# Graph convolution over eight batches: scores and masked rows kept in PSUM, sums over time respread

## Chip, cores and metric

One core of one Trainium2 chip runs the program. Its engines are TensorE (PE in the profile; PEld is its weight load), VectorE (DVE), ScalarE (ACT) and GpSimd (POOL); SyncE (SP) issues transfers. The metric is device time in microseconds (us).

## What is computed

For each of B=8 batches, x has C=128 channels, N=512 nodes and T=64 times. All data are fp32. Cut to what matters:

```python
xw = einsum('bcnt,dc->bdnt', x, W_w) + W_b
h = transpose(xw, (0, 3, 2, 1)).sum(axis=1)            # sum over time: [b, n, c]
e = h @ a_vec[:c] + transpose(h @ a_vec[c:], (0, 2, 1))
adj1 = softmax(relu(einsum('btnc,mc->bnm', x_in, memory) * scale))
adj2 = softmax(relu(einsum('bnc,bmc->bnm', h, h) * scale))
adj_f = stack([adj1, adj2], -1) @ fc_w[0] + fc_b[0]
adj_w = softmax(e * cw + adj_f * cwa)
adj = adj_w where among the int(0.8 n) largest of its row, else 0
xh = einsum('bcnt,bnm->bcmt', xw, adj)                 # then theta, conv_w, conv_b
out = (...) * emb + x
```

## The kernel before

The channel products are folded into one 128x128 matrix P, so per time step the work is: x times the batch's 512x512 matrix adj, then P. fp32 operands are split into a high and a low part of a faster matmul type; high-high, high-low and low-high products are added.

**Main loop.** 256 steps g, 32 per batch b, each with two time steps s. TensorE runs node(g, 0), node(g, 1) (12 matmuls each, L337 to L339, into ps_y) and channel_mix(g-2) (6 matmuls, L361 to L363, into ps_out). GpSimd makes x's low part (L520) and adds x to the result (L530), ScalarE makes high parts (L473, L486) and the output's bias (L479), DVE makes y's low part in split_y (L678) and scales the output in scale_out (L685). DVE's step is scale_out(g-3), split_y(g-1), then its side work. TensorE's mix of a step waits until scale_out has emptied ps_out.

**Side work.** A batch is also 64 units u, two per step; each engine calls side(b, u) twice per step. On TensorE the even unit's side stands between node(g, 0) and node(g, 1), the odd unit's behind the mix. The side work prepares adj of the next batch, in four tiles i of 128 rows. Lists of units (MAKE, SEARCH, SPREAD, MASK, and MAKE_1 and so on for batch 1) say when. A tile that is made at unit m goes: scores on TensorE into ps_adj's two banks (m), Relu on ScalarE into the SBUF tile work (m+1), row maxima on DVE (m+2, score_max, L580), first_term on DVE (m+3, L594), Exp on ScalarE (m+3), coefficients on DVE (m+4), the second half scaled on ScalarE (m+5), attention on DVE (m+6: L600 and L601), logits on GpSimd (m+7, L510), row maximum (m+8), Exp (m+9), reciprocal (m+10), normalise (m+11, L439, into prob). Tiles 0 and 1 of a batch are made in the last units of the batch two before, tiles 2 and 3 in the batch before; those of batch 1 all in batch 0.

Then DVE searches the 103 smallest values of each row in 13 rounds (L621, L630), each over two tiles, spread over SPREAD units from SEARCH; at MASK it writes the masked row (apply_mask, L634), ScalarE takes its high part (L445), and two units later DVE its low part (low_adj, L638). TensorE's first node of a batch waits for these low parts.

**Sums over time.** h of a batch r needs 32 chunk sums (add_time, L568) on DVE, each of one 512 KB chunk that SP loads into one of five slots of stage. For r from 2 on they are done in batch r-2, at units 11*j//8, that is 0 to 42; SP's queue issues a refill two units after each sum, between the loads of x and the stores of the output. project_h (unit 45, L278) and project_wh (unit 47, L290 to L292) use ps_adj too, as does sum_bias (unit 0).

All engines run in program order with semaphores; work has three slots, ps_adj is one pair of banks.

Of the kernel before, what the change touches and what calls it, by code (L numbers as in the profile page):

```python
# [8 lines left out]
ALU = mybir.AluOpType  # L9
# [5 lines left out]
NT = N // P  # L15
# [22 lines left out]
MAKE = [49, 52, 10, 16]  # L38
SEARCH = [0, 0, 30, 30]
SPREAD = [30, 30, 30, 30]  # L40
MASK = [31, 32, 60, 61]

MAKE_1 = [5, 8, 22, 26]
SEARCH_1 = [20, 20, 38, 38]
SPREAD_1 = [18, 18, 20, 20]
MASK_1 = [38, 39, 59, 60]
# [3 lines left out]

def making(b, u, offset):

    tiles = [(b + 2, i) for i in (0, 1) if b + 2 != 1 and MAKE[i] + offset == u]
    if b + 1 == 1:
        tiles += [(1, i) for i in range(NT) if MAKE_1[i] + offset == u]
    else:
        tiles += [(b + 1, i) for i in (2, 3) if MAKE[i] + offset == u]
    return [(a, i) for a, i in tiles if 0 <= a < B]


def searching(b, u):
    start, spread = (SEARCH_1, SPREAD_1) if b + 1 == 1 else (SEARCH, SPREAD)
    if not 0 <= b + 1 < B:
        return []
    return [(b + 1, i, n) for i in range(NT) for n in range(ROUNDS) if start[i] + n * spread[i] // ROUNDS == u]
# [11 lines left out]
def chunks_at(u):  # L77
    return [j for j in range(CHUNKS) if 11 * j // 8 == u]


def refills_at(u):
    return [j for j in range(CHUNKS) if 11 * j // 8 + 2 == u]


def build(nc, x, xt, x_time, w_nat, w_t, w_b, theta_t, conv_t, conv_b, mem_t, a_vec, cw, cwa, fc, emb, out):

    with ExitStack() as ctx:
# [111 lines left out]

        def sums_done(r):  # L200

            return CHUNKS * (r + 1 if r == 0 else r)
# [4 lines left out]
        def _(sp):  # L207
# [42 lines left out]
            for u in range(UNITS):  # L250
                for j in refills_at(u):
                    load_chunk(CHUNKS + j + STAGE)
            load_xt(3)
            for g in range(STEPS + 3):
                load_xt(g + 4)
                if g < STEPS:
                    for u in (2 * (g % PAIRS), 2 * (g % PAIRS) + 1):
                        for j in refills_at(u):
                            load_chunk((g // PAIRS + 2) * CHUNKS + j + STAGE)
# [6 lines left out]
        def _(pe):  # L266
# [8 lines left out]
            def project_h(r):  # L275
                pe.wait_ge(summed, sums_done(r))
                pe.wait_ge(relu_done, r * NT)
# [9 lines left out]
            def project_wh(r):  # L287
                pe.wait_ge(h_sb, r + 1)
                banks = wh_banks(r)
# [5 lines left out]
            def scores(a, i):  # L295
# [7 lines left out]
                if i > 0:  # L303
                    pe.wait_ge(relu_done, a * NT + i)
# [3 lines left out]
                for k, other in enumerate((mem_split, h_split)):  # L308
                    nc.tensor.matmul(ps_adj[:, k, :], h_split[:, 0, tile], other[:, 0, :], start=True, stop=False)
                    nc.tensor.matmul(ps_adj[:, k, :], h_split[:, 0, tile], other[:, 1, :], start=False, stop=False)  # L310
                    last = nc.tensor.matmul(ps_adj[:, k, :], h_split[:, 1, tile], other[:, 0, :], start=False, stop=True)
                last.then_inc(s_done, 1)

            def side(b, u):
                r = b + 2
                if r < B:
                    if r == 1:
                        for j in refills_at(u):
# [23 lines left out]
            def sum_bias(b):  # L342
                if b == 0:
                    pe.wait_ge(relu_done, NT)
                    pe.wait_ge(erow_ready, 2)
                else:
                    pe.wait_ge(relu_done, (b + 1) * NT + 2 if b + 1 < B else B * NT)
# [36 lines left out]
        def _(act):  # L384
# [31 lines left out]
            def relu(a, i):  # L416
                act.wait_ge(s_done, a * NT + i + 1)
                if i >= WB:
                    act.wait_ge(logit_sum, a * NT + i - WB + 1)
                nc.scalar.activation(work[:, i % WB, :, :].rearrange("p s m -> p (s m)"), ps_adj[:, :, :].rearrange("p s m -> p (s m)"), ACT.Relu, scale=SCALE).then_inc(relu_done, 1)  # L420

            def exps(a, i):
                act.wait_ge(sneg_ready, a * NT + i + 1)
                w = work[:, i % WB, :, :]
                nc.scalar.activation(w[:, 0, :], w[:, 0, :], ACT.Exp, bias=sneg[:, i, 0:1], accum_out=ssum[:, i, 0:1])
                nc.scalar.activation(w[:, 1, :], w[:, 1, :], ACT.Exp, bias=sneg[:, i, 1:2], accum_out=ssum[:, i, 1:2]).then_inc(exp_done, 1)
# [14 lines left out]
            def high_adj(a, i):  # L441
# [3 lines left out]
                nc.scalar.copy(adj_hi[:, a % 2, i, :], prob[:, i, :]).then_inc(ahi_ready, 1)  # L445
# [303 lines left out]
```

## Time and profile before

| | us |
|---|---|
| median of 3 runs (2040.6 to 2046.1) | 2041.31 |
| the profiled execution | 2040.88 |
| its span in the trace | 2039.1 |
| TensorE busy in the span | 1911.1 (94%) |
| DVE busy | 1722.2 (84%) |
| GpSimd busy | 1561.3 (77%) |
| ScalarE busy | 959.4 (47%) |

The profile is one execution. Busy time is the time in which an engine had an instruction under way; matmuls are pipelined and their ends modelled, so two matmuls that each show 389 ns start 227 ns apart. Idle time of an engine is listed with what released the instruction after it. Times in the rows count from the start of the span.

### The profile page before, as it was taken

How to read it: one execution, taken by the hardware profiler on the slowest of the kernel's cores; microseconds unless marked ns; L12 is line 12 of the kernel's file. 1: busy time of each engine (PE TensorE's matmuls, PEld its weight loads, DVE VectorE, ACT ScalarE, POOL GpSimd, SP SyncE). 2: the span in 40 equal slices, each digit the busy share in tenths (PEclk: the TensorE clock that was granted, in tenths of full speed). 3: DMA queues.
4: the chain of work that ended last, by engine and by line, in shares of the span. 5: the costliest groups of instructions: out<-in, count | busy, mean ns of one | idle time of the engine just before them, and what ended most of it. 6: DMA issues, size and time to landing. Idle time of an engine off the chain costs nothing.

```text
span 2039.1 us, 25479 instructions
## 1 busy us (share of the span) xinstructions
PE 1911.1 (94%) x8196; PEld 1544.1 (76%) x8196; DVE 1722.2 (84%) x2939; ACT 959.4 (47%) x1376; POOL 1561.3 (77%) x1316
## 2 busy tenths in 40 slices
PE   0949989999999999999999999999999999999997
PEld 0427867887788877887788877888778888888886
DVE  7796999999979999899989999799989787643333
ACT  0315544645455454545445554544546454444442
POOL 0105877888788888887888878888888888888886
PEclk9979999999999999999999999999999999999999
DMA  9847989799998999999998999999998889989996
GB/s 357 303 159 221 306 268 265 205 314 291 317 270 230 332 296 320 227 281 305 313 288 218 325 288 324 245 253 329 300 263 202 230 221 234 232 218 235 231 232 174
DMA packets 150082, 541.45 MB, mean 266 GB/s; under 512 B 17088, under 2 KB 17600, under 8 KB 149952
## 3 DMA queue, kind: packets, MB, share of 16 engines
q1 hardware_dynamic: 113088, 405.59, 57.3%
q0 software_dynamic: 36864, 134.23, 34.5%
q8 instruction: 68, 1.11, 0.2%
q14 instruction: 62, 0.51, 0.1%
HBM read 405.54 MB, written 134.22 MB: 265 GB/s over the span
## 4 chain that ended last, share of the span: by engine, by line
PE 57%; DVE 37%; issue 3%; DMA 2%; POOL 0%; ACT 0%; POOLq 0%; SPq 0%; DVEq 0%; ACTq 0%
PE ps_y L337 14%; PE ps_y L338 14%; PE ps_y L339 14%; DVE low L621 6%; DVE o_sb L685 6%; DVE y_lo L678 5%; DVE xs L568 5%; DVE rest L630 5%; PE ps_out L361 4%; PE ps_out L363 4%; PE ps_out L362 4%; DVE work L600 3%; DVE adj_lo L638 2%; DMA stage<-x_time_dram 2%; DVE prob L634 1%
## 5 line engine op out<-in xcount | busy, mean ns | idle before, releaser
L530 POOL TENSOR_TENSOR o_sb<-o_sb,x_nat 128x512 f32<-128x512 f32 x512 | 660.9, 1327 | 294.1 <-DVE o_sb L685 217.4
L337 PE MATMUL ps_y<-adj_hi,xt_hi 128*128 128x512 f32 x2048 | 804.6, 393 | 26.9 <-DVE adj_lo L638 26.9
L338 PE MATMUL ps_y<-adj_lo,xt_hi 128*128 128x512 f32 x2048 | 800.1, 391 | 0.0
L339 PE MATMUL ps_y<-adj_hi,xt_lo 128*128 128x512 f32 x2048 | 799.8, 391 | 0.0
L520 POOL TENSOR_TENSOR xt_lo<-xt_in,xt_hi 128x512 fp32r<-128x512 f32 x512 | 680.8, 1367 | 75.5 <-ACT xt_hi L473 75.5
L685 DVE TENSOR_TENSOR o_sb<-ps_out,emb_sb 128x512 f32<-128x512 f32 x512 | 330.6, 687 | 267.0 <-PE ps_out L363 266.8
L486 ACT CAST y_hi<-ps_y 128x512 fp32r<-128x512 f32 x512 | 292.5, 584 | 479.0 <-PE ps_y L339 478.6
L337 PEld LDWEIGHTS ps_y<-adj_hi,xt_hi 128*128 128x128 f32 x2048 | 387.1, 189 | 112.3 <-DVE adj_lo L638 30.2
L338 PEld LDWEIGHTS ps_y<-adj_lo,xt_hi 128*128 128x128 f32 x2048 | 386.9, 189 | 81.6 <-issue 1.4
L339 PEld LDWEIGHTS ps_y<-adj_hi,xt_lo 128*128 128x128 f32 x2048 | 386.3, 189 | 81.0
L678 DVE TENSOR_TENSOR y_lo<-ps_y,y_hi 128x512 fp32r<-128x512 f32 x512 | 328.0, 683 | 7.6 <-ACT y_hi L486 7.6
L479 ACT COPY x_nat<-bias_e 128x1024 f32<-128x1024 f32 x256 | 269.6, 1053 | 119.2 <-POOL o_sb L530 73.7
L568 DVE TENSOR_REDUCE xs<-stage 128x16 f32<-128x1024 f32 x224 | 269.8, 1214 | 12.0 <-DMA stage<-x_time_dram 10.4
L473 ACT CAST xt_hi<-xt_in 128x1024 fp32r<-128x1024 f32 x256 | 268.4, 1049 | 0.0
L630 DVE MATCH_REPLACE8 rest<-low,rest 128x512 f32<-128x512 f32 x384 | 257.7, 682 | 0.0
L621 DVE MAX8 low<-rest 128x8 f32<-128x512 f32 x384 | 247.6, 685 | 0.7
L361 PE MATMUL ps_out<-y_hi,p_split 128*128 128x512 f32 x512 | 202.9, 396 | 34.1 <-DVE o_sb L685 33.9
L524 POOL DMA_DIRECT2D x_nat<-x_dram x256 | 229.3, 896 | 0.0
L363 PE MATMUL ps_out<-y_lo,p_split 128*128 128x512 f32 x512 | 201.9, 394 | 0.0
L362 PE MATMUL ps_out<-y_hi,p_split 128*128 128x512 f32 x512 | 201.7, 394 | 0.0
L361 PEld LDWEIGHTS ps_out<-y_hi,p_split 128*128 128x128 f32 x512 | 97.0, 189 | 62.7 <-issue 41.6
L510 POOL TENSOR_TENSOR prob<-prob,work 128x512 f32<-128x512 f32 x32 | 43.0, 1344 | 104.9 <-DVE work L601 104.9
(89 smaller groups left out, 1116.8 us busy)
## 6 DMA issues: line engine op xcount, KB each, us to landing
xt_in<-xt_dram SPq DMA_DIRECT2D x256, 512.0 KB, 4.7
x_nat<-x_dram POOLq DMA_DIRECT2D x256, 512.0 KB, 7.9
out_dram<-o_sb SPq DMA_DIRECT2D x256, 512.0 KB, 5.1
stage<-x_time_dram SPq DMA_DIRECT2D x224, 512.0 KB, 8.2
stage<-x_dram SPq DMA_DIRECT2D x32, 512.0 KB, 4.4
cw_sb<-cw_dram SPq DMA_DIRECT2D x1, 1024.0 KB, 8.1
cwa_sb<-cwa_dram SPq DMA_DIRECT2D x1, 1024.0 KB, 10.3
memT_sb<-mem_t_dram SPq DMA_DIRECT2D x1, 256.0 KB, 5.6
```

The source lines that it names most:

```text
L337: nc.tensor.matmul(o, xt_hi[:, g % XS, s, i, :], hi, start=i == 0, stop=False)
L338: nc.tensor.matmul(o, xt_hi[:, g % XS, s, i, :], lo, start=False, stop=False)
L339: last = nc.tensor.matmul(o, xt_lo[:, g % XS, s, i, :], hi, start=False, stop=i == NT - 1)
L361: nc.tensor.matmul(o, p_split[:, 0, :], y_hi[:, g % YB, s, :], start=True, stop=False)
L486: nc.scalar.copy(y_hi[:, g % YB, s, :], ps_y[g % YP][:, s, :]).then_inc(yh_ready, 1)
L520: nc.gpsimd.tensor_tensor(xt_lo[:, g % XS, s, :, :], xt_in[:, g % XT, s, :, :], xt_hi[:, g % XS, s, :, :], ALU.subtract).then_inc(xl_ready, 1)
L530: nc.gpsimd.tensor_tensor(o_sb[:, g % OB, s, :], o_sb[:, g % OB, s, :], x_nat[:, g % XN, s, :], ALU.add).then_inc(row_done, 1)
L568: V.tensor_reduce(xs[:, j * CN:(j + 1) * CN], stage[:, c % STAGE, :, :], AX.X, ALU.add).then_inc(summed, 1)
L621: found = step(V.max(low8[:, i, :], values))
L630: replaced[a, i, n] = step(V.match_replace(rest[:, i, :], low8[:, i, :], values, MARK))
L678: V.tensor_tensor(y_lo[:, g % YB, s, :], ps_y[g % YP][:, s, :], y_hi[:, g % YB, s, :], ALU.subtract).then_inc(yl_ready, 1)
L685: V.tensor_tensor(o_sb[:, g % OB, s, :], ps_out[:, s, :], emb_sb[:, :], ALU.mult).then_inc(scaled_ready, 1)
```

## The change

The Relu'd scores and the first Exp stay in PSUM (score_banks: ps_adj, and ps_y's first pair for tiles 1 and 3 of batch 0); the second Exp goes from PSUM to work. score_max and attention read them there, attention's first product is written there. apply_mask writes its row to a bank of ps_adj (masked_bank), and high and low parts are taken from there. As ps_adj is held longer, TensorE's waits move: the scores of a tile wait for attention of the tile before (attn_ready) in place of its Relu, sum_bias waits for Exp, project_h for attention and two low parts, apply_mask for attention. The lists of units change. The chunk sums of r from 3 on run at every second unit from unit 46 of batch r-3 to unit 44 of batch r-2 (sum_at); those of r=2 stay. SP's refills follow two units behind.

The diff, without context (... stands for what is left out):

```diff
-MAKE = [49, 52, 10, 16]
-SEARCH = [0, 0, 30, 30]
-SPREAD = [30, 30, 30, 30]
+MAKE = [49, 55, 10, 16]
+SEARCH = [3, 3, 31, 31]
+SPREAD = [28, 28, 29, 29]
-MAKE_1 = [5, 8, 22, 26]
-SEARCH_1 = [20, 20, 38, 38]
-SPREAD_1 = [18, 18, 20, 20]
-MASK_1 = [38, 39, 59, 60]
+MAKE_0 = [49, 52, 10, 16]
+SEARCH_0 = [0, 0, 30, 30]
+SPREAD_0 = [30, 30, 30, 30]
+MAKE_1 = [4, 10, 22, 28]
+SEARCH_1 = [22, 22, 40, 40]
+SPREAD_1 = [16, 16, 19, 19]
+MASK_1 = [38, 39, 60, 61]
+def make_at(a, i):
+    if a == 1:
+        return MAKE_1[i]
+    return (a - (2 if i < 2 else 1)) * UNITS + (MAKE_0 if a == 0 else MAKE)[i]
 def making(b, u, offset):
-    tiles = [(b + 2, i) for i in (0, 1) if b + 2 != 1 and MAKE[i] + offset == u]
-    if b + 1 == 1:
-        tiles += [(1, i) for i in range(NT) if MAKE_1[i] + offset == u]
-    else:
-        tiles += [(b + 1, i) for i in (2, 3) if MAKE[i] + offset == u]
-    return [(a, i) for a, i in tiles if 0 <= a < B]
+    return [(a, i) for a in range(b, b + 3) for i in range(NT)
+            if 0 <= a < B and make_at(a, i) + offset == b * UNITS + u]
 def searching(b, u):
-    start, spread = (SEARCH_1, SPREAD_1) if b + 1 == 1 else (SEARCH, SPREAD)
-    if not 0 <= b + 1 < B:
+    a = b + 1
+    if not 0 <= a < B:
-    return [(b + 1, i, n) for i in range(NT) for n in range(ROUNDS) if start[i] + n * spread[i] // ROUNDS == u]
+    start = SEARCH_0 if a == 0 else SEARCH_1 if a == 1 else SEARCH
+    spread = SPREAD_0 if a == 0 else SPREAD_1 if a == 1 else SPREAD
+    return [(a, i, n) for i in range(NT) for n in range(ROUNDS) if start[i] + n * spread[i] // ROUNDS == u]
 def masking(b, u, offset):
...
-def chunks_at(u):
-    return [j for j in range(CHUNKS) if 11 * j // 8 == u]
-def refills_at(u):
+def sum_at(r, j):
+    return 11 * j // 8 if r == 2 else (r - 3) * UNITS + PROJECT_H + 1 + 2 * j
+SUM_AT = {}
+for r in range(2, B):
+    for j in range(CHUNKS):
+        SUM_AT.setdefault(sum_at(r, j), []).append((r, j))
+def chunks_at(b, u):
+    return SUM_AT.get(b * UNITS + u, []) if b >= 0 else []
+def refills_at(b, u):
+    return SUM_AT.get(b * UNITS + u - 2, []) if b >= 0 else []
+def folds_at(u):
...
         def wh_banks(r):
+        def score_banks(a, i):
+            return ps_y[0] if a == 0 and i % 2 == 1 else ps_adj
+        def masked_bank(i):
+            return ps_adj[:, (0, 1, 1, 0)[i], :]
         def sums_done(r):
...
-                for j in refills_at(u):
+                for j in folds_at(u):
-                        for j in refills_at(u):
-                            load_chunk((g // PAIRS + 2) * CHUNKS + j + STAGE)
+                        for r, j in refills_at(g // PAIRS, u):
+                            load_chunk(r * CHUNKS + j + STAGE)
...
             def project_h(r):
-                pe.wait_ge(relu_done, r * NT)
+                if r > 0:
+                    pe.wait_ge(attn_ready, r * NT)
+                    pe.wait_ge(alo_ready, (r - 1) * NT + 2)
             def fold_time(j):
...
             def project_wh(r):
+                if r == 1:
+                    pe.wait_ge(attn_ready, NT)
+                    pe.wait_ge(alo_ready, 2)
...
-                if i > 0:
-                    pe.wait_ge(relu_done, a * NT + i)
+                if a == 0 and i >= 2:
+                    pe.wait_ge(attn_ready, i - 1)
+                if a > 0:
+                    pe.wait_ge(attn_ready, a * NT + i)
-                    nc.tensor.matmul(ps_adj[:, k, :], h_split[:, 0, tile], other[:, 0, :], start=True, stop=False)
-                    nc.tensor.matmul(ps_adj[:, k, :], h_split[:, 0, tile], other[:, 1, :], start=False, stop=False)
-                    last = nc.tensor.matmul(ps_adj[:, k, :], h_split[:, 1, tile], other[:, 0, :], start=False, stop=True)
+                    o = score_banks(a, i)[:, k, :]
+                    nc.tensor.matmul(o, h_split[:, 0, tile], other[:, 0, :], start=True, stop=False)
+                    nc.tensor.matmul(o, h_split[:, 0, tile], other[:, 1, :], start=False, stop=False)
+                    last = nc.tensor.matmul(o, h_split[:, 1, tile], other[:, 0, :], start=False, stop=True)
             def side(b, u):
-                        for j in refills_at(u):
+                        for j in folds_at(u):
...
             def sum_bias(b):
-                    pe.wait_ge(relu_done, NT)
+                    pe.wait_ge(exp_done, NT)
-                    pe.wait_ge(relu_done, (b + 1) * NT + 2 if b + 1 < B else B * NT)
+                    pe.wait_ge(exp_done, (b + 1) * NT + 2 if b + 1 < B else B * NT)
...
             def relu(a, i):
+                banks = score_banks(a, i)[:, :, :].rearrange("p s m -> p (s m)")
+                nc.scalar.activation(banks, banks, ACT.Relu, scale=SCALE).then_inc(relu_done, 1)
+            def exps(a, i):
+                act.wait_ge(sneg_ready, a * NT + i + 1)
+                banks = score_banks(a, i)
-                nc.scalar.activation(work[:, i % WB, :, :].rearrange("p s m -> p (s m)"), ps_adj[:, :, :].rearrange("p s m -> p (s m)"), ACT.Relu, scale=SCALE).then_inc(relu_done, 1)
-            def exps(a, i):
-                act.wait_ge(sneg_ready, a * NT + i + 1)
-                w = work[:, i % WB, :, :]
-                nc.scalar.activation(w[:, 0, :], w[:, 0, :], ACT.Exp, bias=sneg[:, i, 0:1], accum_out=ssum[:, i, 0:1])
-                nc.scalar.activation(w[:, 1, :], w[:, 1, :], ACT.Exp, bias=sneg[:, i, 1:2], accum_out=ssum[:, i, 1:2]).then_inc(exp_done, 1)
+                nc.scalar.activation(banks[:, 0, :], banks[:, 0, :], ACT.Exp, bias=sneg[:, i, 0:1], accum_out=ssum[:, i, 0:1])
+                nc.scalar.activation(work[:, i % WB, 1, :], banks[:, 1, :], ACT.Exp, bias=sneg[:, i, 1:2], accum_out=ssum[:, i, 1:2]).then_inc(exp_done, 1)
             def scale_second(a, i):
...
-                nc.scalar.copy(adj_hi[:, a % 2, i, :], prob[:, i, :]).then_inc(ahi_ready, 1)
+                nc.scalar.copy(adj_hi[:, a % 2, i, :], masked_bank(i)).then_inc(ahi_ready, 1)
             def side(b, u):
...
             def score_max(a, i):
-                V.tensor_reduce(sneg[:, i, :], work[:, i % WB, :, :], AX.X, ALU.max, negate=True).then_inc(sneg_ready, 1)
+                V.tensor_reduce(sneg[:, i, :], score_banks(a, i)[:, :, :], AX.X, ALU.max, negate=True).then_inc(sneg_ready, 1)
             def coefficients(a, i):
...
             def attention(a, i):
-                w0, w1 = work[:, i % WB, 0, :], work[:, i % WB, 1, :]
+                first, second = score_banks(a, i)[:, 0, :], work[:, i % WB, 1, :]
-                after(step(V.scalar_tensor_tensor(w0, w0, coef[:, i, 0:1], w1, ALU.mult, ALU.add)))
-                V.tensor_tensor(w0, w0, cwa_sb[:, i, :], ALU.mult).then_inc(attn_ready, 1)
+                after(step(V.scalar_tensor_tensor(first, first, coef[:, i, 0:1], second, ALU.mult, ALU.add)))
+                V.tensor_tensor(work[:, i % WB, 0, :], first, cwa_sb[:, i, :], ALU.mult).then_inc(attn_ready, 1)
             def row_max(a, i):
...
             def apply_mask(a, i):
+                dve.wait_ge(attn_ready, (a + 1) * NT + i - 1 if i >= 2 and 2 <= a + 1 < B else (a + 1) * NT)
-                V.scalar_tensor_tensor(prob[:, i, :], rest[:, i, :], MARK, prob[:, i, :], ALU.is_gt, ALU.mult).then_inc(masked, 1)
+                if a == 0 and i == 2:
+                    dve.wait_ge(erow_ready, 2)
+                V.scalar_tensor_tensor(masked_bank(i), rest[:, i, :], MARK, prob[:, i, :], ALU.is_gt, ALU.mult).then_inc(masked, 1)
             def low_adj(a, i):
-                V.tensor_tensor(adj_lo[:, a % 2, i, :], prob[:, i, :], adj_hi[:, a % 2, i, :], ALU.subtract).then_inc(alo_ready, 1)
+                V.tensor_tensor(adj_lo[:, a % 2, i, :], masked_bank(i), adj_hi[:, a % 2, i, :], ALU.subtract).then_inc(alo_ready, 1)
             def make_bias(b):
...
+                for a, j in chunks_at(b, u):
+                    add_time(a, j)
-                if 1 < r < B:
-                    for j in chunks_at(u):
-                        add_time(r, j)
```

## Rows read from the trace of the kernel before

**Rows 1.** The page's busy time, share of the span and instructions by engine.
```profile
PE 1911.1 (94%) x8196; PEld 1544.1 (76%) x8196; DVE 1722.2 (84%) x2939; ACT 959.4 (47%) x1376; POOL 1561.3 (77%) x1316
```

**Rows 2.** The list of waits: who waited for whom: us in total, times, longest.
```profile
PE ps_out L361 <- DVE o_sb L685: 33.9, 20, 3.8
...
PE ps_y L337 <- DVE adj_lo L638: 26.9, 7, 24.9
...
DVE xs L568 <- DMA stage<-x_time_dram: 10.4, 3, 4.9
```

**Rows 3.** Windows from:to, length, busy us, TensorE's clock, DMA share, GB/s.
```profile
155.80:402.80 247.00, 236.01 (x1003) 193.11 (x1004) 226.53 (x384) 126.82 (x188) 186.60 (x157) 0.96 0.87 256
402.80:1344.40 941.60, 921.89 (x4033) 755.27 (x4032) 887.26 (x1484) 477.56 (x685) 783.75 (x658) 1.00 0.98 286
1344.40:1579.90 235.50, 231.26 (x1010) 189.50 (x1009) 222.46 (x372) 119.55 (x172) 195.93 (x165) 0.99 0.95 275
1579.90:1805.00 225.10, 224.87 (x992) 185.89 (x991) 172.58 (x323) 109.88 (x152) 195.46 (x165) 1.00 0.90 229
```

**Rows 4.** Timeline of TensorE, first matmuls of two steps: start, length, line.
```profile
655.73 0.39 PE L337 MATMUL ps_y<-adj_hi,xt_hi 128*128 128x512 f32 x1
...
662.53 0.39 PE L337 MATMUL ps_y<-adj_hi,xt_hi 128*128 128x512 f32 x1
```

**Rows 5.** Groups by line and shape: count, busy us, mean ns, idle before.
```profile
L685 DVE TENSOR_TENSOR o_sb<-ps_out,emb_sb 128x512 f32<-128x512 f32 x512 | 330.6, 687 | 267.0 <-PE ps_out L363 266.8
...
L600 DVE SCALAR_TENSOR_TENSOR work<-work,coef 128x512 f32<-128x512 f32 x32 | 70.6, 2205 | 0.6 <-ACT work L431 0.6
L638 DVE TENSOR_TENSOR adj_lo<-prob,adj_hi 128x512 fp32r<-128x512 f32 x32 | 62.1, 1956 | 0.1
...
L634 DVE SCALAR_TENSOR_TENSOR prob<-rest,prob 128x512 f32<-128x512 f32 x32 | 45.5, 1438 | 0.0
...
L601 DVE TENSOR_TENSOR work<-work,cwa_sb 128x512 f32<-128x512 f32 x32 | 28.0, 876 | 1.1
...
L278 PE MATMUL ps_adj<-xs,wT_sb 128*128 128x512 f32 x14 | 8.2, 669 | 34.3 <-DVE pb_split L693 34.3
...
L292 PE MATMUL ps_adj<-a_sb,hT 128*128 128x1 f32 x56 | 7.4, 253 | 0.0
...
L644 DVE SCALAR_TENSOR_TENSOR bias_e<-ps_adj,cb_sb,emb_sb 128x512 f32<-128x512 f32 x8 | 6.0, 745 | 1.4 <-PE ps_adj L352 1.4
```

**Rows 6.** Timeline of all engines at L600's place in batch 1, GpSimd beside DVE.
```profile
620.26 2.76 POOL L530 TENSOR_TENSOR o_sb<-o_sb,x_nat 128x512 f32<-128x512 f32 x2
...
621.15 4.92 DVE L600 SCALAR_TENSOR_TENSOR work<-work,coef 128x512 f32<-128x512 f32 x1
...
622.76 2.75 POOL L520 TENSOR_TENSOR xt_lo<-xt_in,xt_hi 128x512 fp32r<-128x512 f32 x2
```

**Rows 7.** Timeline of DVE in batch 0, a stretch without idle time.
```profile
257.88 0.18 DVE L584 RECIPROCAL coef<-ssum 128x2 f32<-128x2 f32 x1
...
258.35 2.33 DVE L568 TENSOR_REDUCE xs<-stage 128x16 f32<-128x1024 f32 x2
260.60 1.28 DVE L685 TENSOR_TENSOR o_sb<-ps_out,emb_sb 128x512 f32<-128x512 f32 x2
...
262.99 1.28 DVE L621 MAX8 low<-rest 128x8 f32<-128x512 f32 x2
...
265.50 1.21 DVE L580 TENSOR_REDUCE sneg<-work 128x2 f32<-128x1024 f32 x1
266.62 0.74 DVE L600 SCALAR_TENSOR_TENSOR work<-work,coef 128x512 f32<-128x512 f32 x1
267.40 0.69 DVE L601 TENSOR_TENSOR work<-work,cwa_sb 128x512 f32<-128x512 f32 x1
```

**Rows 8.** Timeline of DVE in the step of 655.73: first search behind the split.
```profile
657.73 1.28 DVE L621 MAX8 low<-rest 128x8 f32<-128x512 f32 x2
```

**Rows 9.** The list of waits, from 155 to 402 us, TensorE.
```profile
PE ps_out L361 <- DVE o_sb L685: 11.0, 3, 3.8
```

## Prediction

> **What bounds the kernel now.** I read the shares of the engines first [rows 1]: TensorE is busy 94% of the span and VectorE (DVE) 84%, so idle time of TensorE counts, and DVE is near enough to cause it. The list of waits says that it does [rows 2]: TensorE waited 33.9 us for DVE to empty ps_out (L685), and 26.9 us for the low parts (L638). Of the latter, 24.9 us is one wait, the longest; it ends at 155.8 us, where batch 0 begins in earnest. What precedes it is the search for batch 0, and the change leaves that in its order. Next come windows by batch [rows 3]: batch 0, batches 1 to 4 together, batch 5, batch 6. A batch of TensorE work without a wait is 32 steps of 6.80 us (two successive steps start at 655.73 and 662.53, [rows 4]), or 217.6 us; twelve matmuls of the bias and 24 of the scores at 0.227 us add 8.2 us; project_h and project_wh are two wide matmuls like L278 and four short ones like L292, about 2.5 us [rows 5]: 228.3 us, call it **228.5**. Batches 1 to 4 take 941.6 us, 235.4 each, and batch 5 235.5; batch 0 takes 247.0. So about 34.6 us lie above the floor in batches 1 to 5 and 18.5 us in batch 0; batch 6 has next to nothing. This is all there is to win.
>
> **Why DVE is late.** By line [rows 5], DVE's products and low parts vary in cost: L600 has a mean of 2205 ns, L638 1956 ns, L634 1438 ns, L601 876 ns, while L685 and L644 of the same size take 687 and 745 ns. The slow ones read two tensors from SBUF, the steady ones one from PSUM. The timeline shows the cause [rows 6]: L600 starts at 621.15 and ends at 626.07, beside four GpSimd additions that ran from 620.26 to 625.5 without a break; where GpSimd rests it takes 0.74 us [rows 7]. So a product of two SBUF tensors waits until GpSimd's run ends.
>
> **The change, part by part.**
>
> *Operands in PSUM.* L600, L601 and L638 each have one PSUM input afterwards. At 0.75, 0.69 and 0.69 us, the 32 of each give back 47, 6 and 40 us of DVE time, 93 us in all, some 13 us per batch. This is DVE's time, not the span's: it pays where TensorE waits for DVE, at most down to 228.5 us per batch. What no row shows is DVE writing to PSUM. The nearest rows are reads from it, equal to SBUF's within 0.06 us; I take no extra, and between -0.05 and +0.1 us for each of the eight such writes per batch, that is -0.4 to +0.8 us of DVE time. ScalarE's Relu and one Exp now write PSUM in place; that engine is busy half the time [rows 3], which covers it, and without that cover each 0.1 us would delay the chain to attention by as much.
>
> The Trainium skill ("VectorE: DVE Perf Modes", The TRN2 errata) gives a PSUM source 120 cycles of fixed cost against 58 for SBUF. As an estimate from that page, 65 ns on each of 16 moved instructions would be 1 us of DVE per batch and 0.1 us on each wait below; L644 in the rows shows no such difference from L600 unhindered.
>
> *The mask.* L634 still reads rest and prob from SBUF; only its output moves. Its 23 us above an unhindered 0.7 us I leave where they are; the other end is that they vanish, which gives DVE 3 us per batch more.
>
> The Trainium skill ("SBUF — State Buffer", Who interferes with whom) says that a DVE instruction with two SBUF inputs contends with a GpSimd read, by its inputs alone. By this the mask stays slow; no row has such an instruction with its output in PSUM.
>
> *The sums over time.* 32 reductions of 1.13 us (two from 258.35 to 260.60, [rows 7]) move from units 0 to 42, 1.45 per step, to every second unit, one per step. In batches 1 to 5 that takes 0.5 us per step out of the first two thirds of a batch. Their loads on SP's queue move with them, two units behind the sums as before, and stores and x loads queue behind them as before. DVE waited for a chunk three times in the span, 10.4 us [rows 2], so I cost the loads at nothing; if that cover went, a late sum would hold up the same queue of DVE by up to the longest of those waits, 4.9 us. Batch 0 is different: it keeps all 32 sums of r=2 and gets nine of r=3 besides.
>
> *The new wait.* The scores stay in ps_adj until DVE has read them, so TensorE's scores of tile 3 (unit 16) and tile 1 (unit 55) now wait for attention of the tile before, which DVE does **in the same unit**. Behind it in TensorE's queue stands the rest of the step, so every bit of it is span. I work out DVE's place from the prices in [rows 7]: 2.4 for a scale and a split (260.60 to 262.99), 2.5 for a round of search on two tiles, 1.1 for a maximum, 0.5 for coefficients, 0.7 for a first term (as L600), 1.5 for the two products of attention. Undelayed, DVE is free for unit work 2.0 us after TensorE's step begins (657.73 [rows 8] less 655.73). Units 12 and 13: 1.1 maximum, 1.1 sum, 0.7 first term, 2.5 search; DVE is done at 7.4, which is 0.6 in the next step. Units 14 and 15: 2.4 + 0.5 + 1.1 + 2.5, done at 7.1, or 0.3. Unit 16: 2.4 + 1.5 gives 4.2. TensorE asks after 12 matmuls, at 2.72, and waits 1.5, with 0.1 to hand over **1.6 us**. Unit 55 likewise: units 52 and 53 leave DVE at 0.0 to 0.7 (the first term may meet GpSimd), then 2.4 + 1.1 + 2.5 + 1.5 makes 7.5 to 8.2 against the end of the step at 6.8: 0.8 to 1.5, say **1.5 us**. Bounds for each: 0.6 us (no lag), and 4 us (a run of four additions ahead of it, [rows 6]). The other waits ask for things long done: project_h (unit 45) for low parts of unit 34, sum_bias (unit 0) for exponentials of unit 58, apply_mask for DVE's own earlier products; I cost them at nothing, since three units or more of DVE's order lie between.
>
> *Batch 0.* Here tile 3 of batch 1 (unit 28) waits in this way while DVE is overloaded. Units 22 and 23: 2.0 + 5.0 + 2.3 = 9.3, less 8.2 (a step with scores), leaves 1.1; units 24 and 25 add 2.4 + 5.0 + 1.1 + 1.8, less 6.8: 4.6; units 26 and 27 add 2.4 + 2.5 + 0.5 + 2.3, less 6.8: 5.5. In unit 28, 5.5 + 2.4 + 2.5 + 1.5 = 11.9 against 2.72: TensorE stands **9 us**. That isn't all loss, since DVE works on, and was the bound here already: TensorE waited 11.0 us for it in this batch, up to 3.8 us at once [rows 9], and the granted clock was 0.96 over the window, against 1.00 in batches 1 to 4 [rows 3]. So I count DVE's work behind unit 22. Contention removed: about 11 us (L600 and L638 there, of some 13 per batch). Nine more sums: +10. Two double rounds moved from units 20 and 21, where DVE had room, to behind unit 22: +5. DVE starved after TensorE's long waits (9 us at unit 28; at units 49 and 55 the same count gives 2 to 5): about +4. That is +8; DVE was idle for 20 us of this window [rows 3], mostly early, and some of it takes a little in: **+7 us**, between 0 and +14.
>
> **The sum.** Batches 1 to 4: 941.6 us become 4 times 231.6 (228.5 + 1.6 + 1.5), 926.4, so -15.2. Batch 5 makes no tile at unit 55: 235.5 becomes 230.1, -5.4. Batch 6 has the wait at unit 16: +0.9 with a lighter DVE. Batch 0: +7. In all -12.7 from the profiled execution's 2040.9 us (span 2039.1 and 1.8 around it), which lies 0.4 us below the median of 2041.3: 2028.2 or 2028.6, I write **2028.5**.
>
> **Rivals.**
> *Clean to the floor:* DVE reaches units 16 and 55 without lag (ten waits of 0.6 to 0.7 us) and batch 0 costs nothing: 34.6 less 6.6 is 28 us, 2013. For it: 13 us per batch given back to DVE. Against: the count at unit 28.
> *Slower, by the wait for attention:* the scores stand behind DVE's queue. If the first term or the mask meets a long GpSimd run, DVE comes late by 3.5 us and each wait is some 4.5 us: a batch is 237.5, and with +10 in batch 0 the time is 2041 + 10 + 10 = 2061. It decides from waits of 2.7 us each, a lag of 2 us (34.6 less 7, over ten waits). Against it: the loads of units 12 to 15 and 52 to 55 fill a step and no more.
> *Won and lost again:* batch 0 at +14 and waits of 2 us, 34.6 - 14 - 20: 2041, or 2038 with one of the two milder.
> *It doesn't do what it says:* PSUM operands wait for GpSimd too. Then all the contention stays, and the new waits and batch 0 come on top: about 2062. Eight L644 and 512 L685 speak against it [rows 5].
>
> **How the numbers follow.** A change under 0.3% (6 us) can't be told from none. Forecast, 2022 to 2035: 0.52; clean, below 2022: 0.18; won and lost, 2035 to 2047: 0.18; slower: 0.10 by attention and 0.02 by the port. That is faster 0.70, same 0.18, slower 0.12. The range leaves out about a tenth on each side: 2013 to 2044.
>
> **What would show it.** L600, L601 and L638 near 0.7 us each and L634 still above 1 us; the waits of L361 for L685 gone from batches 1 to 5; in their place scores (L309 of before) waiting for attention's second product once at unit 16 and once at unit 55, 1 to 2 us each; one wait of about 9 us at unit 28 of batch 0; windows of some 231.5 us for batches 1 to 4, and of 250 to 260 for batch 0. The sum is wrong if batch 0 swallows the rest, or if the waits for attention are above 2.7 us.

## Result and profile after

The changed kernel has a median of 2031.48 us (12 runs, 2026.8 to 2037.2) beside 2040.88 us for the kernel before (12 runs, 2039.0 to 2046.1): a ratio of 0.9953 [0.994, 0.9967], faster by 9.4 us. The forecast was 2028.5. The profiled execution of after took 2029.0 us, 11.9 less than that of before, with a span of 2027.2. Below, lines are those of the changed kernel; L638, L639, L675, L679, L725 are L600, L601, L634, L638, L685 of before, and on TensorE L324, L346, L374, L398 are the first matmul of project_wh (L290), the scores (L309), the first node matmul (L337) and the mix (L361); L659 and L718 are the search (L621) and split_y (L678).

The page's shares of engines, after, answer to [rows 1]:

```profile
PE 1904.3 (94%) x8196; PEld 1541.0 (76%) x8196; DVE 1631.9 (81%) x2939; ACT 959.2 (47%) x1376; POOL 1554.2 (77%) x1316
```

DVE does the same 2939 instructions in 90 us less. The windows of batch 0, batches 1 to 4, batch 5 and batch 6, after (columns as in [rows 3]):

```profile
156.60:412.40 255.80, 236.59 (x1003) 192.17 (x1004) 224.01 (x389) 125.63 (x186) 185.52 (x156) 0.96 0.89 265
412.40:1338.00 925.60, 916.38 (x4033) 753.71 (x4032) 831.33 (x1488) 477.62 (x685) 780.35 (x659) 1.00 0.99 291
1338.00:1568.20 230.20, 228.86 (x1010) 188.57 (x1009) 198.15 (x363) 119.18 (x172) 195.30 (x166) 1.00 0.94 266
1568.20:1792.20 224.00, 223.35 (x986) 184.68 (x985) 163.52 (x320) 109.77 (x154) 192.15 (x163) 1.00 0.89 226
```

Batches 1 to 4 lost 16.0 us and batch 5 lost 5.3; batch 0 gained 8.8 and the stretch ahead of it 0.8. The groups by line and shape (count, busy us, mean ns, idle before), after, answer to [rows 5]:

```profile
L675 DVE SCALAR_TENSOR_TENSOR ps_adj<-rest,prob 128x512 f32<-128x512 f32 x32 | 41.2, 1293 | 0.2
L638 DVE SCALAR_TENSOR_TENSOR ps_adj<-ps_adj,coef,work 128x512 f32<-128x512 f32 x30 | 22.5, 751 | 0.0
L679 DVE TENSOR_TENSOR adj_lo<-ps_adj,adj_hi 128x512 fp32r<-128x512 f32 x32 | 21.6, 681 | 0.1
L639 DVE TENSOR_TENSOR work<-ps_adj,cwa_sb 128x512 f32<-128x512 f32 x30 | 20.7, 692 | 1.0
```

The three lines with a PSUM operand now take a steady 0.7 us: 2205 became 751, 1956 became 681, 876 became 692 ns. The mask still reads two SBUF tensors; its mean is nearly twice the 0.68 us of its shortest one.

From the list of waits of TensorE, after (us in total, times, longest), four lines of the whole span; the last line is the only one of batches 1 to 5:

```profile
PE ps_adj L346 <- DVE work L639: 23.5, 13, 8.9
PE ps_y L374 <- DVE adj_lo L679: 21.6, 1, 21.6
...
PE ps_adj L324 <- DVE adj_lo L679: 6.7, 1, 6.7
PE ps_out L398 <- DVE o_sb L725: 6.0, 4, 3.9
...
PE ps_adj L346 <- DVE work L639: 10.6, 9, 1.4
```

The same list of before for batches 1 to 5 (402.8 to 1579.9 us):

```profile
PE ps_out L361 <- DVE o_sb L685: 21.9, 15, 2.3
PE ps_y L337 <- DVE adj_lo L638: 1.8, 5, 0.9
```

So 23.7 us of waiting for emptied banks and low parts went, and 10.6 us of scores waiting for attention came: nine waits, five at unit 16 and four at unit 55. That is 13.1 of the 21.3 us that batches 1 to 5 lost. The other 8 stand as busy time of TensorE (921.9 became 916.4, 231.3 became 228.9): a matmul's record of 0.39 us overlaps the next one's start by 0.16 when nothing waits, so the lists show every wait too short. Counted from start to start, where two matmuls of batches 1 to 5 stand over 0.24 us apart, the time above 0.227 us fell from 39.8 to 18.7 us, nearly all that was gained: 29.3 became 12.0 ahead of the first node matmul, the mix and the scores, and the rest of the fall is at the matmuls behind them. The timelines of DVE and TensorE, after, at unit 16 of batch 1 and at unit 28 of batch 0 show how (start, length; in brackets the idle time ahead and its releaser):

```profile
472.44 1.28 DVE L718 TENSOR_TENSOR y_lo<-ps_y,y_hi 128x512 fp32r<-128x512 f32 x2
473.64 0.75 DVE L638 SCALAR_TENSOR_TENSOR ps_adj<-ps_adj,coef,work 128x512 f32<-128x512 f32 x1
474.42 0.69 DVE L639 TENSOR_TENSOR work<-ps_adj,cwa_sb 128x512 f32<-128x512 f32 x1
...
475.17 0.50 PE L346 MATMUL ps_adj<-mem_split,h_split 128*128 128x512 f32 x1 [1.34 <-DVE work L639]
...
264.29 1.28 DVE L718 TENSOR_TENSOR y_lo<-ps_y,y_hi 128x512 fp32r<-128x512 f32 x2
265.49 1.28 DVE L659 MAX8 low<-rest 128x8 f32<-128x512 f32 x2
...
267.99 0.76 DVE L638 SCALAR_TENSOR_TENSOR ps_adj<-ps_adj,coef,work 128x512 f32<-128x512 f32 x1
268.78 0.69 DVE L639 TENSOR_TENSOR work<-ps_adj,cwa_sb 128x512 f32<-128x512 f32 x1
...
269.53 0.79 PE L346 MATMUL ps_adj<-mem_split,h_split 128*128 128x512 f32 x1 [8.86 <-DVE work L639]
```

TensorE's scores start right behind the second product. At unit 16 only the step's own scale and split stand ahead of that product; at unit 28 a round of search does besides, on a DVE that was already late.

### The profile page after: what moved, and what is told of

It is laid out like the page before. It is cut to its first block, busy times and chain, and to the rows that moved or that the text cites. A ratio compares the mean times of both kernels' runs of the same rounds, so it can differ in the third digit from the quotient of the medians.

```text
span 2027.2 us, 25518 instructions
## 1 busy us (share of the span) xinstructions
PE 1904.3 (94%) x8196; PEld 1541.0 (76%) x8196; DVE 1631.9 (81%) x2939; ACT 959.2 (47%) x1376; POOL 1554.2 (77%) x1316
## 4 chain that ended last, share of the span: by engine, by line
PE 78%; DVE 18%; DMA 2%; issue 1%; POOL 0%; ACT 0%; POOLq 0%; SPq 0%; DVEq 0%; ACTq 0%
PE ps_y L374 20%; PE ps_y L375 20%; PE ps_y L376 20%; PE ps_out L400 5%; PE ps_out L398 5%; PE ps_out L399 5%; DVE low L659 4%; DVE rest L668 4%; DVE xs L606 2%; DVE y_lo L718 2%; DVE o_sb L725 2%; DMA stage<-x_time_dram 2%; PE ps_adj L346 1%; PE ps_adj L347 1%; PE ps_adj L348 1%
## 5 line engine op out<-in xcount | busy, mean ns | idle before, releaser
L374 PE MATMUL ps_y<-adj_hi,xt_hi 128*128 128x512 f32 x2048 | 802.7, 392 | 21.6 <-DVE adj_lo L679 21.6
L558 POOL TENSOR_TENSOR xt_lo<-xt_in,xt_hi 128x512 fp32r<-128x512 f32 x512 | 666.0, 1333 | 80.7 <-ACT xt_hi L511 80.7
L725 DVE TENSOR_TENSOR o_sb<-ps_out,emb_sb 128x512 f32<-128x512 f32 x512 | 331.1, 688 | 338.8 <-PE ps_out L400 338.4
L524 ACT CAST y_hi<-ps_y 128x512 fp32r<-128x512 f32 x512 | 297.0, 589 | 573.0 <-PE ps_y L376 572.9
L374 PEld LDWEIGHTS ps_y<-adj_hi,xt_hi 128*128 128x128 f32 x2048 | 386.2, 189 | 104.2 <-DVE adj_lo L679 22.5
L718 DVE TENSOR_TENSOR y_lo<-ps_y,y_hi 128x512 fp32r<-128x512 f32 x512 | 327.7, 682 | 7.5 <-ACT y_hi L524 7.3
L659 DVE MAX8 low<-rest 128x8 f32<-128x512 f32 x384 | 247.2, 683 | 0.7
L398 PE MATMUL ps_out<-y_hi,p_split 128*128 128x512 f32 x512 | 199.9, 390 | 6.1 <-DVE o_sb L725 6.0
L399 PE MATMUL ps_out<-y_hi,p_split 128*128 128x512 f32 x512 | 199.6, 390 | 0.0
L398 PEld LDWEIGHTS ps_out<-y_hi,p_split 128*128 128x128 f32 x512 | 96.2, 188 | 28.2 <-issue 7.1
```

Source lines behind the costliest of these rows:

```text
L374: nc.tensor.matmul(o, xt_hi[:, g % XS, s, i, :], hi, start=i == 0, stop=False)
L398: nc.tensor.matmul(o, p_split[:, 0, :], y_hi[:, g % YB, s, :], start=True, stop=False)
L558: nc.gpsimd.tensor_tensor(xt_lo[:, g % XS, s, :, :], xt_in[:, g % XT, s, :, :], xt_hi[:, g % XS, s, :, :], ALU.subtract).then_inc(xl_ready, 1)
L659: found = step(V.max(low8[:, i, :], values))
L718: V.tensor_tensor(y_lo[:, g % YB, s, :], ps_y[g % YP][:, s, :], y_hi[:, g % YB, s, :], ALU.subtract).then_inc(yl_ready, 1)
L725: V.tensor_tensor(o_sb[:, g % OB, s, :], ps_out[:, s, :], emb_sb[:, :], ALU.mult).then_inc(scaled_ready, 1)
```

## Experiments

Each run is compared with runs of the kernel before on the same chip. e1 to e4 share one set of runs of before (2039.4 us), e5 to e8 a second from the same chip (2039.4), e9 to e11 a third from another (2040.9). Line numbers are each kernel's own.

**The parts alone.** e1 is the kernel before with only the new plan of the sums.

```diff
-def chunks_at(u):
-    return [j for j in range(CHUNKS) if 11 * j // 8 == u]
+def sum_at(r, j):
+    return 11 * j // 8 if r == 2 else (r - 3) * UNITS + PROJECT_H + 1 + 2 * j
...
-                        for j in refills_at(u):
-                            load_chunk((g // PAIRS + 2) * CHUNKS + j + STAGE)
+                        for r, j in refills_at(g // PAIRS, u):
+                            load_chunk(r * CHUNKS + j + STAGE)
```

> The kernel before with the respread of the chunk sums alone (r from 3 on at every second unit); operands and lists of units as before. Theory (both parts are needed: the operands give DVE time, the respread puts it where TensorE would wait): DVE's products still wait for GpSimd (L600 near 2.2 us, L638 near 2.0 us), batches 1 to 4 stay at 233 to 235.5 us, with the waits moved from the middle of a batch to its end, where sums now lie beside masks and low parts; batch 0 gets nine sums and loses about 5 us; in all 2036 to 2043 us. Rival A (the respread alone makes the gain): batches 1 to 5 near 229 us with no new waits, about 2015 to 2025 us. Rival B (the operands alone make it): no gain, batch 0 loses 5 to 10 us: 2043 to 2050 us.

Measured: 2025.56 us (2021.0 to 2030.1), 0.9929 [0.9915, 0.9942]: a larger gain, 13.8 us, than the whole change makes. From its groups and its list of waits of TensorE, which counts the 24.7 us ahead of batch 0 (L616 is L600 of before, L650 is L634, L654 is L638, L353 is L337, L377 is L361):

```profile
L650 DVE SCALAR_TENSOR_TENSOR prob<-rest,prob 128x512 f32<-128x512 f32 x32 | 59.7, 1872 | 0.0
...
L616 DVE SCALAR_TENSOR_TENSOR work<-work,coef 128x512 f32<-128x512 f32 x32 | 44.8, 1401 | 0.6 <-ACT work L447 0.6
...
L654 DVE TENSOR_TENSOR adj_lo<-prob,adj_hi 128x512 fp32r<-128x512 f32 x32 | 42.0, 1320 | 0.1
```

```profile
PE ps_y L353 <- DVE adj_lo L654: 32.3, 10, 24.7
PE ps_out L377 <- DVE o_sb L700: 19.9, 15, 3.8
```

Nothing was moved to PSUM, yet the products fell from 2205 to 1401 ns and the low parts from 1956 to 1320, while the mask rose from 1438 to 1872: how often DVE meets GpSimd depends on where in the step it stands. The expectation that each part needs the other fell here. How much of the 13.8 us is the lighter step and how much the fewer meetings, this run doesn't separate.

e2 is the changed kernel with the sums of all batches where they were.

```diff
-    return 11 * j // 8 if r == 2 else (r - 3) * UNITS + PROJECT_H + 1 + 2 * j
+    return (r - 2) * UNITS + 11 * j // 8
```

> The changed kernel with all chunk sums back at units 0 to 42 (1.45 per step). Theory (both parts are needed): L600's successor stays at 0.75 us, but DVE comes to unit 16 with one more sum ahead of it, so the wait of scores for attention there grows from 1.5 to about 2.7 us, and behind it TensorE waits for ps_out again (about 2.5 us around unit 36); unit 55 has no wait; batches 1 to 5 at 233 to 237 us, batch 0 some 4 us shorter than in the changed kernel (its nine sums are gone): 2035 to 2050 us. Rival B (the operands alone make the gain): batches 1 to 5 at 231 us or less, batch 0 at 250: 2020 to 2027 us.

Measured: 2029.68 us (2027.3 to 2032.7), 0.9955 [0.9943, 0.9967], a gain of 9.7 us and better than expected. The waits of TensorE in batches 1 to 5:

```profile
PE ps_adj L346 <- DVE work L639: 12.3, 5, 2.5
PE ps_out L398 <- DVE o_sb L725: 4.1, 8, 0.7
```

The wait at unit 16 is 2.5 us with the denser sums, as expected, but those at unit 55 are gone, since no sum stands there. So the parts give 13.8 and 9.7 us, and together 9.4: the gains overlap, and something is lost besides.

**The waits for attention.** e3 moves tiles 2 and 3 of batch 1 forward, to where DVE is not yet late; e4 moves tile 3 of the later batches by one unit, behind attention instead of beside it.

```diff
-MAKE_1 = [4, 10, 22, 28]
+MAKE_1 = [4, 10, 16, 23]
```

> The changed kernel with tiles 2 and 3 of batch 1 made at units 16 and 23 in place of 22 and 28, so that scores of tile 3 stand behind the mix of a step and find attention done. Theory (batch 0 is bound by DVE's work, and the 9 us that TensorE stands at unit 28 is time that it would lose anyway): the 9 us wait vanishes, waits of TensorE for ps_out come back around units 26 to 38 with about the same sum (7 to 9 us), batch 0 stays within 3 us of the changed kernel's 255.8 us: 2028 to 2032 us. Rival C (the wait for attention is itself the loss in batch 0): batch 0 falls by 6 to 9 us to about 248: 2022 to 2025 us.

```diff
-MAKE = [49, 55, 10, 16]
+MAKE = [49, 55, 10, 17]
```

> The changed kernel with tile 3 of batches 2 to 7 made at unit 17 in place of 16: its scores stand behind the mix of the step, where attention of tile 2 has been done for some 2.5 us. Theory (each wait for attention is span where DVE is not the bound): the waits of 1.5 us at unit 16 (five batches) and 0.8 us in batch 6 vanish, nothing comes in their place; batches 1 to 4 at 229.7 us, batch 5 at 228.7: 8 us less than the changed kernel, about 2023 us. Rival D (DVE bounds these batches too, so what is saved at unit 16 is lost later): batches stay at 231 us, 2031 us.

e3: 2026.58 us (2025.0 to 2033.2), 0.9943 [0.9929, 0.9957]. Batch 0 takes 252.9 us against 255.8, and its list of waits of TensorE, without the first wait for low parts, begins:

```profile
PE ps_out L398 <- DVE o_sb L725: 10.3, 6, 3.2
PE ps_adj L346 <- DVE work L639: 4.1, 3, 2.8
```

The 9 us wait is gone and waits for the output come in its place (10.3 us, against 4.9 in the changed kernel): the long wait itself was worth some 2.9 us, by one profile of each. e4: 2019.24 us (2017.6 to 2022.6), 0.9906 [0.9893, 0.9919]; the waits at unit 16 are gone and 1.4 us for low parts is all that came. Batch 1 to 6 waits of TensorE for DVE in e4:

```profile
PE ps_adj L346 <- DVE work L639: 4.3, 4, 1.7
PE ps_y L374 <- DVE adj_lo L679: 1.4, 1, 1.4
```

By the profiles, batches 1 to 6 are 7.3 us shorter than in the changed kernel (1372.5 against 1379.8), for 8.3 us of waits taken away at unit 16. So in the steady batches such a wait is span, nearly to its full length. Another 2.0 us lie in batch 0, and 2.1 ahead of it, where this edit changes nothing: two profiles can differ by that much there, and the smaller differences of batch 0 named here are no surer than that.

**What holds the bank.** e5 is e1 with only the masked row in PSUM; the scores leave PSUM with their Relu, as before. e8 is the changed kernel again, on the same chip.

```diff
+        def masked_bank(i):
+            return ps_adj[:, (0, 1, 1, 0)[i], :]
...
-                nc.scalar.copy(adj_hi[:, a % 2, i, :], prob[:, i, :]).then_inc(ahi_ready, 1)
+                nc.scalar.copy(adj_hi[:, a % 2, i, :], masked_bank(i)).then_inc(ahi_ready, 1)
...
+                if r > 0:
+                    pe.wait_ge(alo_ready, (r - 1) * NT + 2)
```

> The respread of the sums with the masked row alone in PSUM (apply_mask writes to ps_adj, high and low part read it there); the scores leave PSUM with Relu as before the change, so no scores wait for attention. Theory (the PSUM operands give DVE time, and it is the waits for attention that take it back): L638's successor falls to 0.7 us, L600 stays near 2.2 us; the waits for low parts at a batch's start (0.9 to 2.7 us in the respread alone) shrink to under 0.5; batches 1 to 5 at 230 to 232 us, batch 0 at 247 to 249 us; 5 to 9 us less than the respread alone, about 2018 us. Rival (PSUM operands bring nothing once the sums are respread): 2024 to 2027 us.

> The changed kernel itself, beside the others on one chip, for a direct comparison with the respread alone (2025.6 us). If the PSUM operands with their new waits really take back a part of what the respread alone gives, it lies 3 to 8 us above 2025.6; if both are the same and the first comparison was another chip's, within 2 us of it.

e5: 2013.95 us (2013.6 to 2015.8), 0.9876 [0.9861, 0.989], a gain of 25.5. e8: 2032.47 (2028.3 to 2039.6), 0.9967 [0.9955, 0.9978]. So the scores in PSUM, with their waits and the lists of units made for them, **cost 18.5 us**, although they give DVE its products at 0.75 us. Windows of e5 for batch 0 and batches 1 to 4:

```profile
155.30:404.10 248.80, 236.14 (x1002) 192.95 (x1003) 229.76 (x393) 125.69 (x187) 185.79 (x156) 0.96 0.90 268
404.10:1324.20 920.10, 916.03 (x4034) 753.84 (x4033) 854.66 (x1480) 474.81 (x683) 784.34 (x657) 1.00 1.00 293
```

DVE in e5 is busier in batches 1 to 4 than that of the changed kernel (854.7 us against 831.3), and it is faster there all the same. Between the profiles of e5 and e8, batch 0 differs by 6.9 us, batches 1 to 5 by 7.8, the start by 1.6 and batch 6 by 1.0.

e7 puts the sums of r=3 back into batch 1, and e6 joins the edits of e3, e4 and e7.

```diff
-    return 11 * j // 8 if r == 2 else (r - 3) * UNITS + PROJECT_H + 1 + 2 * j
+    return (r - 2) * UNITS + 11 * j // 8 if r <= 3 else (r - 3) * UNITS + PROJECT_H + 1 + 2 * j
```

> The changed kernel with the sums of r=3 back in batch 1 at units 0 to 42, so that batch 0 has none of its nine; r from 4 on stay respread. Theory (with the waits for attention, the nine sums are what batch 0 can't take: they make DVE late at units 48 and 55): batch 0 falls from 255.8 to about 249 us, the waits of scores at units 49 and 55 there vanish, batch 1 rises by about 1 us to 232.7; 5 to 6 us less than the changed kernel. Rival (batch 0 loses by the 9 us wait at unit 28): batch 0 stays above 254 us, total as the changed kernel or 1 us more.

> The changed kernel with three edits at once: tile 3 at unit 17, tiles 2 and 3 of batch 1 at units 16 and 23, sums of r=3 back in batch 1. If their effects add (8 us measured for the first on one profile, 3 for the second, 6 expected of the third): batch 0 at 246 to 248 us, batches 1 to 5 at 228.5 to 231 us, about 2010 to 2014 us. If DVE's work bounds batch 0 whatever the order, 249 us and about 2014 us.

e7: 2028.98 us (2024.6 to 2031.0), 0.9943 [0.9931, 0.9955]. Batch 0 falls from e8's 255.7 to 248.8 us: the nine sums cost 7 us there. But batches 1 and 2 rise to 235.0 and 236.6 us, and the waits of TensorE in these two are

```profile
PE ps_adj L346 <- DVE work L639: 10.0, 4, 4.6
PE ps_out L398 <- DVE o_sb L725: 1.3, 2, 0.7
```

e6: 2019.9 us (2013.5 to 2021.0), 0.9895 [0.9882, 0.9908], where the sum of its parts, 2010 to 2014, was expected: batch 2 takes 236.8 us in it, with a wait of 5.25 us for attention at unit 55. What moving the sums gave back in batch 0, batches 1 and 2 lost again: they take 8.9 us more than in e4, above all by that wait.

**Which half, and which cure.** e11 repeats e5 on another chip. e10 is the changed kernel with the masked row back in SBUF: scores in PSUM, and sums. e9 is e5 with the scores of tiles 1 and 3 alone held in PSUM until attention: behind them no scores come for 14 units in batch 0 and for 22 or more later, while tiles 0 and 2, followed by another after 3 to 6, leave with the Relu. Of its edit against e5 the waits and attention are shown; Relu, maximum and Exp of those tiles follow.

> The respread with the masked row alone in PSUM once more, for a direct comparison with the two runs beside it: about 2014 us, batches 1 to 5 near 230 us.

```diff
-                nc.scalar.copy(adj_hi[:, a % 2, i, :], masked_bank(i)).then_inc(ahi_ready, 1)
+                nc.scalar.copy(adj_hi[:, a % 2, i, :], prob[:, i, :]).then_inc(ahi_ready, 1)
...
-                V.scalar_tensor_tensor(masked_bank(i), rest[:, i, :], MARK, prob[:, i, :], ALU.is_gt, ALU.mult).then_inc(masked, 1)
+                V.scalar_tensor_tensor(prob[:, i, :], rest[:, i, :], MARK, prob[:, i, :], ALU.is_gt, ALU.mult).then_inc(masked, 1)
```

> The changed kernel with the masked row back in SBUF: sums respread, scores in PSUM with their waits, L638 contended as before. Theory (the masked row is the half that pays, the scores the half that costs): waits at units 16 and 55 as in the changed kernel or longer, and waits of 1 to 3 us for low parts at the start of a batch besides; batches 1 to 5 at 232 to 235 us, batch 0 at 255 to 258; 2036 to 2043 us, 4 to 10 us more than the changed kernel. Rival (the two halves contribute alike): at most 2 us more than the changed kernel's 2032 us.

```diff
-                if i > 0:
+                if i == 2:
+                    pe.wait_ge(attn_ready, a * NT + 2)
+                elif i > 0:
                     pe.wait_ge(relu_done, a * NT + i)
...
+                first = ps_adj[:, 0, :] if i % 2 else w0
-                after(step(V.scalar_tensor_tensor(w0, w0, coef[:, i, 0:1], w1, ALU.mult, ALU.add)))
-                V.tensor_tensor(w0, w0, cwa_sb[:, i, :], ALU.mult).then_inc(attn_ready, 1)
+                after(step(V.scalar_tensor_tensor(first, first, coef[:, i, 0:1], w1, ALU.mult, ALU.add)))
+                V.tensor_tensor(w0, first, cwa_sb[:, i, :], ALU.mult).then_inc(attn_ready, 1)
```

> The respread with the masked row in PSUM, and besides the scores of tiles 1 and 3 alone kept in PSUM up to attention; tiles 0 and 2 leave with Relu as before. Behind tiles 1 and 3 no scores follow for at least 14 units, so nobody waits for attention in its own unit. Units as before the change. Theory (holding scores in PSUM costs only through the scores that wait in the same unit): no wait of scores for attention; L600's successor at 0.75 us for the odd tiles, contention left on the even ones; batches 1 to 5 at 228.5 to 230 us, batch 0 within 2 us of 248.8: 1 to 5 us less than the respread with the masked row, about 2011 us. Rival (holding the banks costs in other ways, such as Relu and Exp in place or late bias sums): slower than 2014 us without a wait of scores for attention.

e11: 2014.09 us (2012.4 to 2014.9), 0.9863 [0.985, 0.9876], as e5. e10: 2040.73 us (2031.6 to 2044.6), 0.9993 [0.9979, 1.0008]: with the scores in PSUM and the mask in SBUF the sums' whole gain is given back. Its profile shows one way in which that happens. The timeline of e10 in batch 2 (start, length):

```profile
837.48 2.79 POOL L568 TENSOR_TENSOR o_sb<-o_sb,x_nat 128x512 f32<-128x512 f32 x2
837.62 5.70 DVE L632 SCALAR_TENSOR_TENSOR prob<-e_row,wh,cw_sb 128x512 f32<-128x512 f32 x1
839.99 2.77 POOL L558 TENSOR_TENSOR xt_lo<-xt_in,xt_hi 128x512 fp32r<-128x512 f32 x2
...
854.87 0.80 PE L346 MATMUL ps_adj<-mem_split,h_split 128*128 128x512 f32 x1 [5.10 <-DVE work L639]
```

A first term stands 5.7 us beside a run of four GpSimd additions, DVE has no idle time from there to attention's second product, and the scores that follow 17 us later wait 5.1 us for it. This is the mechanism of the "slower" rival, which named 4.5 us for such a wait. That batch takes 241.2 us in the profile, its neighbours 232. The profiles of e6 and e7 show the same at the same place of batch 2, beside four additions each:

```profile
825.73 5.93 DVE L632 SCALAR_TENSOR_TENSOR prob<-e_row,wh,cw_sb 128x512 f32<-128x512 f32 x1
843.21 0.80 PE L346 MATMUL ps_adj<-mem_split,h_split 128*128 128x512 f32 x1 [5.08 <-DVE work L639]
...
829.43 4.80 DVE L632 SCALAR_TENSOR_TENSOR prob<-e_row,wh,cw_sb 128x512 f32<-128x512 f32 x1
845.78 0.68 PE L346 MATMUL ps_adj<-mem_split,h_split 128*128 128x512 f32 x1 [4.59 <-DVE work L639]
```

So this is the long wait of batch 2 in those two as well. In the profiles of the changed kernel, e2, e3, e4 and e8 no first term takes over 2 us.

e9: **2003.07 us** (2002.3 to 2004.2), 0.9812 [0.9799, 0.9825], 37.8 us below the kernel before and the best of all. Its windows for batch 0, batches 1 to 4 and batch 5:

```profile
155.10:400.20 245.10, 233.18 (x1002) 190.48 (x1003) 223.50 (x394) 126.81 (x188) 185.33 (x156) 0.98 0.91 272
400.20:1314.20 914.00, 914.00 (x4034) 754.29 (x4033) 833.56 (x1485) 477.28 (x685) 781.57 (x658) 1.00 1.00 295
1314.20:1542.70 228.50, 228.50 (x1010) 188.62 (x1009) 200.66 (x363) 119.08 (x172) 196.96 (x166) 1.00 0.96 270
```

TensorE is busy for all of batches 1 to 5, each 228.5 us long, the floor that the forecast worked out; what is left above it lies in batch 0 and ahead of it. The same operand in PSUM, held where no other scores ask for the bank, gains 11 us (2014.1 to 2003.1); held for every tile, with the other lists of units, it costs 18.5. So the operand isn't what costs. That it is the hold, through the scores that wait behind it, fits the 10.6 us of such waits in the changed kernel and e4's gain; what the changed lists alone do, no run separates.

## Why the prediction was right, and where it was not

**The total.** 2031.5 for 2028.5, inside the range, and faster as forecast. The profiled sum is -11.9 against a forecast -12.7; the medians, over runs that spread by 10 us, say -9.4.

**The terms.** Batches 1 to 4: -16.0 against -15.2. Batch 5: -5.3 against -5.4, but not for the reason given: "makes no tile at unit 55" was a misreading, as tile 1 of batch 7 is made there. Its scores start at 1539.6 us without a wait, since the last sums end at unit 44 of that batch; e2 shows the same, in every batch. Batch 6, from its first matmul to that of batch 7: 223.6 before and 224.0 after, +0.4 against +0.9 (its window in [rows 3] ends 1.5 us late). Batch 0: +8.8 against +7, within the bounds given.

**The new waits.** TensorE's gap at unit 16 was 1.49 to 1.53 us in each of batches 1 to 5 (1.6 forecast) and 0.81 in batch 6; at unit 55 1.43, 1.48, 0.88, 0.69 us (1.5); at unit 28 of batch 0 9.02 (9); these count from starts of matmuls, so they are 0.16 above the lists. Counting DVE's queue ahead of the waiting step, from prices of single instructions, held within 0.1 us at units 16 and 28. At unit 55 it held for two batches and was 0.6 and 0.8 us too high for two.

**Operands in PSUM.** Right in size: 32 calls each of L638, L679 and L639 (of the first and last, two more than the 30 listed are in ps_y) at 751, 681 and 692 ns in place of 2205, 1956 and 876 give 93.2 us, as forecast. No extra for PSUM shows: L638 unhindered takes 0.75 us where an unhindered L600 took 0.74 [rows 7]. The 65 ns worked out from the Trainium skill ("VectorE: DVE Perf Modes", The TRN2 errata) don't appear in these rows.

**The mask.** Still hindered, at a mean of 1293 ns. The trace agrees with the Trainium skill ("SBUF — State Buffer", Who interferes with whom): it is the two SBUF inputs that count, and an output in PSUM doesn't free the instruction.

**What failed.** *The sums over time* is the step that missed. It took their spreading as half a us per step, and as a load on batch 0. Alone, they give 13.8 us (e1), more than the whole change, and all that the change adds to them loses 7 (e8's 2032.5 against 2025.6). The sum came out all the same, as it started from the floor and the new waits: it asked how far batches 1 to 5 could fall, and not which part brings them there. Either part alone brings them some two thirds of the way (about 232.8 us a batch in the profiles of e1, which is its slowest run, and of e2), so crediting the fall to the operands was not borne out. For the same reason no rival said that the scores in PSUM might be a loss within a gain; e8 beside e5 puts it at 18.5 us.

*Nothing for the other waits* missed one: project_wh(1) waits 6.7 us for low parts at L324, in the start. It was nearly hidden, as the first node's wait behind it fell from 24.9 to 21.6 us, and the start ended 0.8 us later. e9 has the same wait and starts batch 0 at 155.1 us, so it costs little; the starts of all profiles lie between 154.5 and 158.4 us, and their spread I could not tie to an edit.

*Batch 0* came near by luck, through errors that offset each other. "+10" for nine sums is 2.4 alone (e1: 249.4 us) and 7 with the rest (e7); the PSUM part is +1.8 alone (e2: 248.8), against -2 for its terms (-11, +5, +4); the 9 us wait was worth 2.9 (e3). All of these come from single profiles, which e4 shows to differ by 2 us there without a cause in the code; only the 7 stands clear of that. The terms don't add: the same nine sums cost little alone and 7 us beside the rest.

**Open.** Why runs of one kernel differ by 9 us (e1), 10 (after) or 13 (e10), and by 2 in e5 and e9. First terms of 4.8 to 5.9 us in batch 2 were seen in e6, e7 and e10, with some 5 us of waiting behind each; that such meetings make the spread is not shown.

## What to carry to other kernels

Moving one of two SBUF operands to PSUM freed DVE from GpSimd's runs here, but the bank is then held until DVE has read it: do it for tiles behind which no producer asks for the bank, and let the others leave early. Take each half of a change alone before crediting it: a better spread of DVE's load alone gave more (13.8 us) than the operands alone (9.7), which were meant to be the point. Work out the floor of the bounding engine for a stage first; it says how much there is to win, and e9 reached it, 228.5 us a batch where the terms add to 228.3.

## What the hardware showed beyond that

In these traces a DVE instruction with two SBUF inputs waited not for one GpSimd instruction but for a whole run of them issued back to back: 5.70 us beside four additions of 1.4 us each (e10), 4.92 in [rows 6], against 0.74 unhindered. And the hindrance moves with the schedule: with not one operand changed, e1's products fell from 2205 to 1401 ns and its mask rose from 1438 to 1872.
